# Transposes placed one by one between products on TensorE, in a graph and router kernel

### What does this kernel compute?

```python
# x: (128, 128, 384) float32, adj: (128, 128, 128); two layers, one sample at a time
def layer(h, params):
    u = einsum('bid,bjd->bij', h, h) / sqrt(384)
    delta = softmax(u, axis=-1) * adjacency_matrix
    attn = delta / (sum(delta, axis=-1, keepdims=True) + 1e-10)
    hl, hs, hr = h @ wl.T + b_l, h @ ws.T + b_s, h @ wr.T + b_r
    ctx = (attn * upper) @ hl + diag(attn)[..., None] * hs + (attn * lower) @ hr
    return relu((ctx - mean) / sqrt(var + 1e-12) * g + beta)

x1 = x + layer2(layer1(layernorm(x)))
# then the routed part: softmax over 8 experts, each token through its best expert
route_prob = softmax((layernorm(x1) @ enc_w + enc_b) @ sw_w + sw_b)
out = x1 + expert_ffn(layernorm(x1), argmax(route_prob)) * max(route_prob)
```

### What does the change do?

In the slots with a product, chunk c of h is no longer turned after the right product but inside it: chunk 0 after the second matmul of product chunk 1, chunk 1 after the first and chunk 2 after the second matmul of product chunk 2. The three turns of x1 (half 1) go into the left product at the same places. The turn of delta stays behind the right product. Where h depends on a tail of this or the slot before (`close`, only at the ends of the stage), the three turns of h stay together after delta. The waits move with the turns: those for h (its rows written, the bank of turned h copied) are met at its first chunk, and where rows of x1 were turned before, the wait for their copy too.

```diff
--- before.py
+++ after.py
@@ -418,7 +418,7 @@
 
                 @block.tensor
                 def _(pe):
-                    def turn_h(v, n):
+                    def wait_h(v, n):
                         s, l, key = v
                         if l == 0:
                             pe.wait_ge(h0_ready, s + 1)
@@ -426,17 +426,30 @@
                             pe.wait_ge(tail_done, place(s, 0) + 1)
                         if later(n):
                             pe.wait_ge(hThi_ready, n)
-                        rows = h0 if l == 0 else h1[key % 2]
+
+                    def turn_h_chunk(v, c):
+                        rows = h0 if v[1] == 0 else h1[v[2] % 2]
+                        chunk = pe.transpose(hT_bank[:, c * P:(c + 1) * P], rows[:, c * P:(c + 1) * P], ident[:])
+                        if c == C - 1:
+                            chunk.then_inc(hT_done, 1)
+
+                    def turn_h(v, n):
+                        wait_h(v, n)
                         for c in range(C):
-                            last = pe.transpose(hT_bank[:, c * P:(c + 1) * P], rows[:, c * P:(c + 1) * P], ident[:])
-                        last.then_inc(hT_done, 1)
-
-                    def project(o, l, m, k):
+                            turn_h_chunk(v, c)
+
+                    def project(o, l, m, k, chunk_turn):
 
                         for c in range(C):
                             hi, lo = own_hi[:, l, c, SLOT[k]], own_lo[:, l, c, SLOT[k]]
                             pe.matmul(o, hi, w_hi(l, m, c), start=False, stop=False, skip_group_check=True)
+                            if chunk_turn and c == 2:
+                                chunk_turn(1)
                             pe.matmul(o, hi, w_lo(l, m, c), start=False, stop=False, skip_group_check=True)
+                            if chunk_turn and c == 1:
+                                chunk_turn(0)
+                            if chunk_turn and c == 2:
+                                chunk_turn(2)
                             last = pe.matmul(o, lo, w_hi(l, m, c), start=False, stop=(c == C - 1), skip_group_check=True)
                         return last
 
@@ -454,13 +467,30 @@
                             last = pe.matmul(own_bank[:], lo, own_w_hi, start=False, stop=(c == C - 1), skip_group_check=True)
                         last.then_inc(own_done, 1)
 
-                    def project_left(u, n, k):
+                    def project_left(u, n, k, x1, hT_copies):
+
+                        def chunk_turn(c):
+                            if c == 0:
+                                wait_x1(x1[0], n)
+                            if c < 2:
+                                turn_x1_chunk(*x1, c)
+                            else:
+                                turn_x1_last(*x1, hT_copies)
+
                         pe.wait_ge(leftseed_ready, n + 1)
-                        project(left_bank[:, 0:D], u[1], 0, k).then_inc(left_done, 1)
-
-                    def project_right(u, n, k):
+                        project(left_bank[:, 0:D], u[1], 0, k, chunk_turn if x1 else None).then_inc(left_done, 1)
+
+                    def project_right(u, n, k, h, x1_out):
+
+                        def chunk_turn(c):
+                            if c == 0:
+                                if x1_out:
+                                    pe.wait_ge(x1T_copied, x1_out[0] + 1)
+                                wait_h(h, n + 2)
+                            turn_h_chunk(h, c)
+
                         pe.wait_ge(rightseed_ready, n + 1)
-                        project(right_bank[:, 0:D], u[1], 2, k).then_inc(right_done, 1)
+                        project(right_bank[:, 0:D], u[1], 2, k, chunk_turn if h else None).then_inc(right_done, 1)
 
                     def turn_delta(n):
                         pe.wait_ge(delta_ready, n + 1)
@@ -489,13 +519,14 @@
                         pe.matmul(o, down_lo, right_hi[:], start=False, stop=True, skip_group_check=True
                                   ).then_inc(ctx_done, 1)
 
-                    def turn_x1_first(s, k, n):
+                    def wait_x1(s, n):
                         pe.wait_ge(x1_ready, s + 1)
                         pe.wait_ge(deltaTlo_ready, n)
                         if later(s):
                             pe.wait_ge(x1T_copied, s)
-                        for c in range(2):
-                            pe.transpose(turned_bank[:, (2 + c) * P:(3 + c) * P], rows[:, k, c * P:(c + 1) * P], ident[:])
+
+                    def turn_x1_chunk(s, k, c):
+                        pe.transpose(turned_bank[:, (2 + c) * P:(3 + c) * P], rows[:, k, c * P:(c + 1) * P], ident[:])
 
                     def turn_x1_last(s, k, n):
                         pe.wait_ge(hThi_ready, n)
@@ -614,21 +645,23 @@
                     def step(i, key):
                         for half, u, _, v, t in slots(i, key):
                             n = passed(i)
+                            turning = half == 1 and sample(i, key, TURN_LAG)
+                            routed = half == 0 and sample(i, key, LOGIT_LAG)
                             if u:
                                 n, odd = number(u, half)
-                                project_left(u, n, odd)
-                                project_right(u, n, odd)
-                            turning = half == 1 and sample(i, key, TURN_LAG)
-                            routed = half == 0 and sample(i, key, LOGIT_LAG)
+                                project_left(u, n, odd, turning, n + 2 if t else UNITS)
+                                close = t and t[1] == 1 and n - place(t[0], 0) < 2
+                                project_right(u, n, odd, None if close else t, routed)
                             counted = half == 1 and batch_end(i, key, PLACE_LAG)
                             scored = half == 1 and batch_end(i, key, LOGIT_LAG)
                             if routed:
                                 pe.wait_ge(x1T_copied, routed[0] + 1)
                                 if routed[1] % BATCH == BATCH - 1:
                                     logits(*routed, n + 2 if t else UNITS)
-                            if turning:
-                                turn_x1_first(*turning, n)
                             if turning and not u:
+                                wait_x1(turning[0], n)
+                                for c in range(2):
+                                    turn_x1_chunk(*turning, c)
                                 turn_x1_last(*turning, UNITS)
                             if counted:
                                 places(*counted, n, u)
@@ -636,9 +669,7 @@
                                 turn_logits(*scored, n)
                             if u:
                                 turn_delta(n)
-                            if turning and u:
-                                turn_x1_last(*turning, n + 2 if t else UNITS)
-                            if t:
+                            if t and close:
                                 turn_h(t, n + 2)
                             if v:
                                 own_products(v, n + 1, 1 - odd)
```

### What did one profiled run look like?

How to read it: one execution, slowest core, us unless ns; L and a number is a source line. 1 busy time by engine, 2 the same in 40 slices (tenths; PEclk the granted TensorE clock), 3 DMA queues, 4 the chain that set the end, 5 groups by cost and what they waited for, 6 DMA issues and landing times. The chain is left out here.

```text
span 2077.7 us, 48080 instructions
## 1 busy us (share of the span) xinstructions
PE 2020.2 (97%) x11971; PEld 1869.0 (90%) x11971; DVE 1690.2 (81%) x5270; ACT 1465.5 (71%) x3800; POOL 1393.7 (67%) x3270
## 2 busy tenths in 40 slices
PE   7999999999999999999999999999999999959997
PEld 6988889999999999999999999999999999848996
DVE  5788888888888888888888888888888888758997
ACT  5777777777777777777777777776777777637775
POOL 3566666666666676666666666667676666655776
PEclk9999999999999999999999999999999999979999
DMA  7101111211111111111111111111111111127995
GB/s 201 30 30 52 39 49 47 105 60 48 44 52 52 44 52 52 43 48 52 47 41 52 48 43 52 52 43 52 52 43 49 52 48 40 35 73 251 280 297 192
DMA packets 92549, 153.01 MB, mean 74 GB/s; under 512 B 17477, under 2 KB 68427, under 8 KB 92274
## 3 DMA queue, kind: packets, MB, share of 16 engines
q1 hardware_dynamic: 74292, 99.22, 16.5%
q0 software_dynamic: 17280, 50.62, 6.4%
q10 hardware_dynamic: 704, 0.10, 0.0%
HBM read 95.71 MB, written 56.92 MB: 73 GB/s over the span
## 5 line engine op out<-in xcount | busy, mean ns | idle before, releaser
L438 PE MATMUL bank<-wT_hi,own_hi 128*128 128x384 f32 x1536 | 513.3, 334 | 2.5 <-ACT bank L682 2.5
L440 PE MATMUL bank<-wT_hi,own_lo 128*128 128x384 f32 x1536 | 514.0, 335 | 0.0
L439 PE MATMUL bank<-wT_lo,own_hi 128*128 128x384 f32 x1536 | 513.1, 334 | 0.0
L452 PE MATMUL bank<-own_hi 128*128 128x512 f32 x768 | 324.2, 422 | 4.8 <-ACT bank L696 4.3
L454 PE MATMUL bank<-own_hi,own_lo 128*128 128x512 f32 x768 | 302.7, 394 | 0.0
L453 PE MATMUL bank<-own_lo,own_hi 128*128 128x512 f32 x768 | 300.2, 391 | 0.0
L438 PEld LDWEIGHTS bank<-wT_hi,own_hi 128*128 128x128 f32 x1536 | 288.4, 188 | 3.0 <-issue 1.9
L440 PEld LDWEIGHTS bank<-wT_hi,own_lo 128*128 128x128 f32 x1536 | 288.4, 188 | 0.0
L439 PEld LDWEIGHTS bank<-wT_lo,own_hi 128*128 128x128 f32 x1536 | 288.3, 188 | 0.0
L705 ACT ACTIVATE bank<-bank,sum_own 128x384 f32<-128x384 f32 x256 | 141.4, 552 | 208.1 <-issue 178.5
L1232 POOL TENSOR_TENSOR own_lo<-hT,own_hi 128x384 fp32r<-128x384 f32 x256 | 260.6, 1018 | 16.1 <-ACT own_hi L748 15.6
(11 more groups left out here) (217 smaller groups left out, 5551.6 us busy)
## 6 DMA issues: line engine op xcount, KB each, us to landing
stage<-buckets SPq DMA_DIRECT2D x71, 388.0 KB, 4.5
x_in<-in_x_dram SPq DMA_DIRECT2D x128, 192.0 KB, 2.6
x_res<-in_x_dram SPq DMA_DIRECT2D x128, 192.0 KB
adj_in<-in_adj_dram SPq DMA_DIRECT2D x128, 64.0 KB, 2.6
buckets<-pads SPq DMA_DIRECT2D x9, 388.0 KB, 4.9
out_dram<-out_rows,row_ids POOLq DMA_INDIRECT x142
buckets<-rows,dest_words POOLq DMA_INDIRECT x128, 2.7
w_top<-in_L_ffn_w_dram SPq DMA_DIRECT2D x2, 768.0 KB
```

Of the source, the lines that this page charges most:

```text
L438: pe.matmul(o, hi, w_hi(l, m, c), start=False, stop=False, skip_group_check=True)
L439: pe.matmul(o, hi, w_lo(l, m, c), start=False, stop=False, skip_group_check=True)
L440: last = pe.matmul(o, lo, w_hi(l, m, c), start=False, stop=(c == C - 1), skip_group_check=True)
L452: pe.matmul(own_bank[:], hi, own_w_hi, start=False, stop=False, skip_group_check=True)
```

### What were the times without the change?

| | |
|---|---|
| median of 3 runs | 2076.92 us |
| profiled execution, its own time | 2079.43 us |
| span of the profile | 2077.7 us |
| TensorE busy | 2020.2 us (97%) |
| VectorE, ScalarE, GpSimd busy | 81%, 71%, 67% |
| granted TensorE clock over the run | 0.99 |
| left and right products (lines 438 to 440), each line | 1,536 matmuls, 334 or 335 ns each |
| own products (lines 452 to 454), each line | 768 matmuls, 422, 391 and 394 ns each |

### What was predicted before the run?

TensorE was taken to set the time in the graph stage. Moving 1,152 turns at no change each summed to 0 us, with no new wait, so 2077 us was predicted, range 2064 to 2085.

### What happened to the run time?

The kernel needs nearly the same time, 0.4% more.

The changed kernel took 2085.43 us (median of 6 runs, 2084.31 to 2086.76) against 2077.02 us for the kernel before (6 runs, 2076.26 to 2077.91): a ratio of 1.004, 95% interval 1.0029 to 1.0052. That is 8.4 us slower, just beyond the stated range. The profiled span grew from 2077.7 to 2084.5 us. The granted clock is the same: 1.00 between 600 and 1400 us in both.

A forecast was written before the change was run, and what follows sets the result against it.

The forecast's parts named there:

- That a lone turn hides nothing: On TensorE, a turn between two products leaves the next weight load nothing longer to hide under: 0.11 us alone.
- The fast rival: On TensorE, a lone turn costs only its columns: 1,152 x 0.05 = 58 us go, 2019 us; faster by over 0.2%: 0.28.
- That alone costs exactly what a row costs: On TensorE, 768 turns of h and 384 of x1 move, none is removed: 1,152 x 0 = 0 us.
- That no new wait arises: Right product ends 0.33 us later (0.66 with x1); 0.32 us slack between GpSimd's mask and the aggregation, so no wait.
- The stated slower way: Later right product makes masks late in half of 256 slots by 0.1 us: 13 us, 2090 us; slower by over 0.2%: 0.25.

### Why was the prediction wrong?

The prediction was 2077 us, within 0.2%, on a range of 2064 to 2085; measured were 2085.43 us against 2077.02 before.

**Main cause.** The change makes many small groups of turns inside the long products, and each further group costs TensorE about 6 ns that a turn in the old row does not. Between full-length products the starts are 173 ns apart; around a lone turn of h they are 175 ns for the product before it, 109 ns for the turn, and 177 ns for the product after. With each turn counted at 109 ns, products and turns together grew by 7.2 us over the graph stage (an estimate: the mean growth of each kind of slot times its number), which is 6.4 ns for each of 1,122 further groups, and the stage as a whole grew by 7.9 us between the two profiled executions. With the same turns at the same places but in rows of three, which leaves 768 fewer groups, the kernel took 2081.89 us, 4.1 us over its kernel before, where the full change lost 8.4: the difference of 4.3 us over 768 groups is 5.6 ns each. By the two intervals this difference is uncertain by some 3 us, and the profiled graph stages are 3.0 us apart.

The 6 ns are an average and not one price. The table has the mean length of a slot from 400 to 1780 us, without slots that are over 40 ns off the median of their kind, and what each kernel adds to it. "Counts" and "logits" are slots that also have the short matmuls for the router. The last column has the kernel in which only the turns of x1 are moved into the left product:

| | before | full change | rows of three | x1 alone |
|---|---|---|---|---|
| half 0, plain | 6,694 ns | +11 | +14 | +5 |
| half 0, logits | 7,653 ns | +13 | -7 | 0 |
| half 1 (x1 turned), plain | 7,027 ns | +38 | +28 | +32 |
| half 1, counts | 7,210 ns | +53 | +19 | +36 |
| graph stage, one profiled execution | 1797.2 us | +7.9 us | +5.0 us | +4.4 us |

Most of the loss thus lies in the 123 slots of half 1, and a group of x1 in the left product costs more (11 ns each with x1 alone) than one of h in the right product (6 ns or less in half 0), because the products behind it take longer to come back to 173 ns: 178, 174, 175, 174 and 178. The own products behind the turns shift by up to 9 ns either way, also in slots whose instructions did not change. Why a product behind a short matmul is 4 to 5 ns slower, and why this tail is longer behind x1, no run here shows.

**That a lone turn hides nothing: right.** The step was that the load of the next weights starts only when the turn does, so a turn costs 0.11 us wherever it stands. Measured after the change: 0.11 alone. A short fp32r matmul of 32 columns cost 0.11 as well, so neither the columns nor the transpose set this. That the load of the next weights does is the reading that is left; no run kept the weights and tested it. The Trainium skill, "TensorE: Matmul & The Clock Gate", section "LDWEIGHTS (loading the stationary operand)", puts the time of a weight load in ns at its columns divided by 1.2; for 128 columns that is an estimate of 107 ns. By that rule, this case's trace agrees with its distances of 108 to 109 ns behind a turn, though it records the load itself at 0.14 or 0.19 us. The fast rival, that a lone turn costs only its columns, wanted 2019 us; with 12 more lone turns in each slot the kernel took 2411.63 us where that rival wanted 2261.

**That alone costs exactly what a row costs, 1,152 x 0 = 0 us: the size was off.** The rows read had hundredths of a microsecond, and 0.2% of this kernel is 4.2 us, under 4 ns for each of 1,152 moved turns. A term of "0.11 against 0.11" could not carry "no change". It measured 6.4 ns a group, some 7 us in all.

**That no new wait arises: wrong, and it is the smaller part.** The step looked at the mask on GpSimd ahead of the aggregation and found 0.32 us of slack in the one tight slot seen. It did not look at the bank of the own products, which ScalarE must fill before TensorE may start them. With h turned inside the right product, that product ends 0.33 us later and ScalarE takes its high part later (0.34 us in the slots read); in one pair of slots the margin of the fill fell from 0.46 to 0.34 us, and in another slot it was missed: the fill ended at 564.92 us, 0.36 after the turn of delta had started, and the load came 0.48 us late. That the one leads to the other was read from the order of ScalarE's copies and not tested. The late slots, over 40 ns above the median of their kind, show what this costs: among the plain ones of half 0 they sum to 2.1 us against 0.3 before. Over all slots of the graph stage they sum to 12.7 against 11.7, so the waits have about 1.0 us of the loss: those ahead of the own products grew by 1.7, those at the aggregation shrank by 0.7. With the turns of h put back behind the masked weights and only x1 turned inside a product, the late slots sum to 11.7 us, the late loads at the aggregation were those of the kernel before (2.8 us, 4 times), and the kernel took 2081.05 us. The stated slower way (masks late in half of the slots by 0.1 us, 2090 us) was not what happened: TensorE's one named wait for a mask was 1.7 us before and 0.8 us after, and though more loads at the aggregation came late (21 against 4), the late slots lost less there. The new waits are rare and uneven, and mostly at the other bank.

**What is not closed.** With only x1 turned inside a product, the 384 lone turns cost 3.2 us, 8 ns each, with an interval of 1.7 to 5.4 us, which holds 6 ns but would hold 13 too. With 12 extra turns in each slot, alone against in a row was 6.8 us, only 2.4 ns for each of 2,816 more groups, because the long row is itself followed by slower products (33 ns in a slot). Against the kernel before, the lone extras are 114 ns each in a plain slot of half 0, 5 over 109, near to the 6. No run moved the turns inside a product and left the number of groups as it was, so what the place costs and what the number of groups costs are not told apart: one row of three inside a product already adds 14 ns to a plain slot of half 0.

### What carries over to other kernels?

In this kernel, with TensorE 97% busy, a short matmul cost 0.11 us wherever it was put, so moving turns between long products gained nothing, and the more groups they formed, the longer the kernel took (2077, 2082 and 2085 us). Before you hide short matmuls under long ones, look in the timeline whether a short one costs more than its columns where it stands now. When a change is repeated a thousand times, ask whether the rows can tell 5 ns: use whole-slot distances or the trace's stamps, not one pair of rounded starts. And when a product ends later with its successor's start unchanged, list every reader of its bank and what that engine does next, not only the one buffer that looked tight.

### What was unexpected?

A product behind a lone turn takes 177 ns instead of 173, and the own products behind a row of turns run at 234, 230, 236, 228, 232, 232, 227, 227 ns before they settle; that settling is there in the kernel before as well. Behind twelve turns in a row the 384-column products took up to 185 ns. The busy time of TensorE rose by 6.3 us (2020.2 to 2026.5) where the profiled span grew by 6.8, yet two groups of products alone seem to have grown by 100: a mean duration on TensorE moves with where a wait for weights is booked. And a slot whose own instructions did not change still grew: with only x1 turned inside a product, the plain slots of half 0 went from 6,694 to 6,700 ns.
